# A fused gated cross-attention and expert layer: order of the first loads, statistics, queries and keys

### What does this kernel compute?

```python
q_hk = (hidden_q @ Wq.T).reshape(b, s, H, K)          # hidden_q = layernorm(x)
q_big = jnp.einsum('bshk,hkq->bshq', q_hk, w_kc_q)
kv_rope = kv_c * cos[None] + _rotate_half(kv_c) * sin[None]
q_r = jnp.einsum('bshq,hqr->bhsr', q_big, W_qr)
k_r = jnp.einsum('bld,hdr->bhlr', kv_rope, W_kr)
scores = jnp.einsum('bhsr,bhlr->bhsl', q_r, k_r)
attn = jax.nn.softmax(scores, axis=-1)
ctx_c = jnp.einsum('bhsl,bld->bhsd', attn, kv_rope)
ctx_lat = jnp.einsum('bhsd,hkd->bshk', ctx_c, w_kc_kv)
out = ctx_lat.reshape(b, s, H * K) @ Wo.T
...
x = x + tanh(g_xattn[0]) * out                         # then the expert part, on layernorm(x)
```

### Which lines change?

Four things move. Fold 0's second weight block (load_a) is loaded ahead of the constants, and the wait ahead of the weights of folds 1 and 2 is on the first context rows instead of the constants. In the prologue ACT instead of DVE copies fold 0's first product, the statistics of the second rows of x go ahead of the low parts of the first, the exponential table is loaded right after the second square root, and the queries of the first batch go ahead of its keys on PE, ACT and DVE; the matmuls on zeros are regrouped (34 become 15). In units 2 and 3 ACT instead of DVE does fold 2's two copies, the copy of transposed probabilities in unit 3 goes behind the exponentials, fold_r(2) goes ahead of the transposes, and in unit 2 the normalisation goes ahead of the low parts of the queries.

```diff
--- before.py
+++ after.py
@@ -246,12 +246,12 @@
 
             load_x(0)
             load_r(0)
+            load_a(0)
             sp.dma_start(con[:, :], consts).then_inc(s["con_loaded"], 16)
             load_ctx(0)
-            load_a(0)
             load_x(1)
             load_ctx(1)
-            sp.wait_ge(s["con_loaded"], 16)
+            sp.wait_ge(ctx_loaded[0], 16)
             for f in range(1, SLOTS):
                 load_r(f)
                 load_a(f)
@@ -422,19 +422,20 @@
                                      src.unsqueeze(2).to_broadcast([P, 2, EI]), ACT.Copy).then_inc(s["pick_made"], 1)
 
             deviation1(0)
+            copy_rT(0)
+            copy_F(0)
             for tt in range(NS):
                 split_nT_hi(tt, tt, "xT1", "xhi1")
-            copy_F(0)
             fold_hi(0)
             deviation1(1)
+            act.preload_act_table(ACT.Exp)
+            q0_hi(0, 0)
             K_split_hi(0)
-            q0_hi(0, 0)
             q0_hi(0, 1)
             copy_rT(1)
             for tt in range(NS, NT):
                 split_nT_hi(tt, tt, "xT1", "xhi1")
             copy_F(1)
-            act.preload_act_table(ACT.Exp)
             K_split_hi(1)
             q0_hi(1, 0)
             q0_hi(1, 1)
@@ -462,14 +463,18 @@
                     q_hi(1, 1)
                 if u == 3 and t:
                     copy_ctx(t - 1, 1)
-                if u and k >= 3:
+                if k == 3:
+                    copy_F(2)
+                if u and k > 3:
                     copy_probT(k - 2)
                 exponentials(k)
                 if k == UNITS + 2:
                     act.wait_ge(s["small_loaded"], 64)
                     copy(gate_hl[:, :, 0, :], gate_raw[:, :, :], "gate_hi")
                     nc.scalar.activation(gain[:, :], gain_raw[:, :], ACT.Tanh).then_inc(s["gain_done"], 1)
-                if k == 2 or u == 0 and k:
+                if k == 2:
+                    copy_rT(2)
+                if k == 2 or k == 3 or u == 0 and k:
                     copy_probT(k - 2)
                 if t == HP - 1 and u < 3:
                     first_weights_hi(u)
@@ -626,15 +631,14 @@
             dve.wait_ge(x_loaded[0], 16)
             variances(x_sb, range(0, NS), 1)
             normed_rows(x_sb, 0, range(0, NS), 1)
-            copy_rT(0)
+            dve.wait_ge(x_loaded[1], 16)
+            variances(x_sb, range(NS, NT), 1)
             for tt in range(NS):
                 split_nT_lo(tt, tt, "xhi1", "xlo1")
-            dve.wait_ge(x_loaded[1], 16)
-            variances(x_sb, range(NS, NT), 1)
             fold_lo(0)
             normed_rows(x_sb, 1, range(NS, NT), 1)
+            q0_lo(0, 0)
             K_split_lo(0)
-            q0_lo(0, 0)
             q0_lo(0, 1)
             for tt in range(NS, NT):
                 split_nT_lo(tt, tt, "xhi1", "xlo1")
@@ -659,8 +663,6 @@
                 ahead = u == 3 and EARLY <= t + 2 < HP
                 if ahead:
                     copy_rT(t + 2)
-                if k == 3:
-                    copy_rT(2)
                 if k == UNITS:
                     fold_lo(2)
                 if u == 1 and t:
@@ -679,17 +681,18 @@
                     q0_lo(1, 1)
                 if k == 1:
                     fold_lo(1)
-                if u == 2 and t + 1 < HP:
+                if u == 2 and t and t + 1 < HP:
                     q_lo(t + 1, 0)
                     q_lo(t + 1, 1)
-                if k == 3:
-                    copy_F(2)
                 if ahead:
                     copy_F(t + 2)
                 if u == 0 and EARLY <= t + 1 < HP:
                     fold_lo(t + 1)
                 if k:
                     normalise(k - 1)
+                if k == 2:
+                    q_lo(1, 0)
+                    q_lo(1, 1)
             normalise(ALL - 1)
             ctx_split_lo(HP - 1, 0)
 
@@ -996,22 +999,18 @@
             hold("zeros_made", 1)
             spin(8, 512)
             fold_r(0)
-            spin(3, P)
+            spin(1, 512)
+            fold_f(0)
             hold("con_loaded", 16)
             for tt in range(NS):
                 transpose_normed(tt, tt, "norm1", "xT1")
-            spin(5, 512)
-            fold_f(0)
-            spin(8, P)
             fold_a(0)
-            spin(3, 512)
+            spin(6, 512)
+            queries(0, 0)
             transpose_keys(0)
-            spin(3, P)
-            queries(0, 0)
-            fold_r(1)
-            spin(4, 512)
             for tt in range(NS, NT):
                 transpose_normed(tt, tt, "norm1", "xT1")
+            fold_r(1)
             fold_f(1)
 
             for k in range(ALL):
@@ -1024,6 +1023,7 @@
                     fold_a(1)
                 if k == 2:
                     queries(1)
+                    fold_r(2)
                 if k == 3:
                     fold_f(2)
                 if u == 3 and EARLY <= t + 2 < HP:
@@ -1041,8 +1041,6 @@
                         fold_b(HP - 1)
                 if u == 1 and t and t + 1 < HP:
                     queries(t + 1)
-                if k == 2:
-                    fold_r(2)
                 if k == 3:
                     fold_a(2)
                 if u == 2 and t:
```

### What does the profiler show before the change?

One profiled execution on the slowest core, in us unless ns is written; L12 is line 12 of the kernel. 1 busy time (PEld: TensorE's weight loads), 2 busy tenths in 40 slices (PEclk: granted clock), 3 DMA queues, 4 the chain that ended last, 5 costly groups with the idle time before them and its releaser, 6 DMA issues.

```text
span 296.0 us, 5346 instructions
## 1 busy us (share of the span) xinstructions
PE 286.4 (97%) x1882; PEld 236.0 (80%) x1882; DVE 228.1 (77%) x413; ACT 153.3 (52%) x310; POOL 67.3 (23%) x48
## 2 busy tenths in 40 slices
PE   8998999999999999999999899999999999999995
PEld 3876777777777776788888788888888888888895
DVE  4797696969696969653788978877787878877886
ACT  3586877777777778883555233223322333233310
POOL 1600000000000000240100443454344434443320
PEclk9999999999999999999999999999999999999999
DMA  7940404040301320121010644554455555544102
GB/s 225 308 104 1 128 3 128 2 128 2 128 0 47 128 89 0 28 81 55 0 55 18 189 141 143 170 175 136 150 159 170 138 156 156 177 154 143 43 0 71
DMA packets 14722, 30.56 MB, mean 103 GB/s; under 512 B 2352, under 2 KB 3504, under 8 KB 14704
## 3 DMA queue, kind: packets, MB, share of 16 engines
q1 hardware_dynamic: 14704, 30.32, 33.4%
HBM read 29.66 MB, written 0.66 MB: 102 GB/s over the span
## 4 chain that ended last, share of the span: by engine, by line
PE 86%; DVE 6%; ACT 5%; issue 2%; DVEq 0%
PE twin L1080 30%; PE twin L1131 15%; PE twin L965 9%; PE twin L952 8%; PE twin L937 5%; PE twin L984 4%; PE twin L938 4%; PE twin L905 3%; PE twin L994 2%; ACT prob L402 2%; PE twin L869 2%; PE twin L852 2%; PE twin L885 1%; DVE nmax L645 1%; DVE Q L788 1%
## 5 line engine op out<-in xcount | busy, mean ns | idle before, releaser
L315 POOL TENSOR_TENSOR ffn_lo<-ffn_raw,ffn_hi 128x768 fp32r<-128x768 f32 x33 | 60.9, 1846 | 181.9 <-ACT ffn_hi L351 181.9
L516 ACT ACTIVATE probT<-twin 128x512 f32<-128x512 f32 x32 | 19.1, 598 | 80.5 <-PE twin L1080 80.5
L1080 PE MATMUL twin<-nT_hi,ffn_hi 128*128 128x512 f32 (+1 forms) x144 | 54.5, 378 | 0.0
L1080 PE MATMUL twin<-nT_lo,ffn_hi 128*128 128x512 f32 (+1 forms) x144 | 54.2, 377 | 0.0
L1080 PE MATMUL twin<-nT_hi,ffn_lo 128*128 128x512 f32 (+1 forms) x144 | 54.2, 376 | 0.0
L1131 PE MATMUL twin<-ffn_hi,Q 128*128 128x256 f32 x264 | 51.7, 280 | 0.8 <-DVE Q L790 0.8
L783 DVE TENSOR_TENSOR prob<-probT 128x512 f32<-128x512 f32 x29 | 45.6, 1572 | 2.2
L351 ACT ACTIVATE probT<-twin 128x1024 f32<-128x1024 f32 x32 | 33.0, 1030 | 25.6 <-PE twin L952 25.4
L645 DVE TENSOR_REDUCE nmax<-twin 128x2 f32<-128x1024 f32 x32 | 39.1, 1221 | 8.7 <-PE twin L938 8.0
L402 ACT ACTIVATE prob<-twin,nmax 128x512 f32<-128x512 f32 x64 | 43.4, 689 | 3.3 <-DVE nmax L645 3.3
L1131 PEld LDWEIGHTS twin<-ffn_hi,Q 128*128 128x128 f32 x264 | 42.5, 188 | 2.7 <-DVE Q L790 1.0
(11 more groups left out here) (119 smaller groups left out, 388.9 us busy)
## 6 DMA issues: line engine op xcount, KB each, us to landing
ffn_raw<-in_w_experts SPq DMA_DIRECT2D x33, 384.0 KB, 3.4
probT<-routed SPq DMA_DIRECT2D x60, 128.0 KB, 2.9
raw_a<-in_w_fold_a SPq DMA_DIRECT2D x8, 320.0 KB, 4.5
raw_b<-in_w_fold_b SPq DMA_DIRECT2D x8, 320.0 KB, 3.3
ffn_raw<-in_w_fold_r SPq DMA_DIRECT2D x8, 288.0 KB, 3.9
x_sb<-in_x SPq DMA_DIRECT2D x2, 256.0 KB, 4.1
result<-normed SPq DMA_DIRECT2D x4, 128.0 KB, 1.8
ctx_sb<-in_ctx SPq DMA_DIRECT2D x2, 128.0 KB, 4.6
```

The costliest lines, as they stand in the source:

```text
L315: nc.gpsimd.tensor_tensor(ffn_lo[slot][:, :], ffn_raw[slot][:, :], ffn_hi[slot][:, :].bitcast(F32), ALU.subtract).then_inc(s["w_lo"], 1)
L1080: last = mm(dst[:, cols], w, y[:, c, cols], start=(n == 0), stop=(n == 3 * NC - 1))
```

### How long did it take before?

| what | value |
|---|---|
| time, median of 3 runs (lowest, highest) | 298.11 us (297.62, 298.12) |
| the profiled execution: time, span | 297.77 us, 296.0 us |
| PE busy | 286.4 us, 97% of the span |
| DVE, ACT, POOL busy | 228.1, 153.3, 67.3 us |
| mean granted TensorE clock | 0.999 of full |
| chain that ended last | PE 86%, DVE 6%, ACT 5%, issue 2% |

### What was expected?

PE was taken as the bound, nearly without gaps from about 33 us. Gains of 0.2 us in the prologue and 0.6 us in units 2 and 3 made 298.1 - 0.8 = 297.3 us, range 296.4 to 298.4.

### Faster or slower?

New time over old: 0.9941, so faster.

| | before | changed |
|---|---|---|
| time, median (lowest, highest) | 297.87 us (297.61, 298.12), 4 runs | 296.16 us (296.10, 296.19), 4 runs |
| ratio | | 0.9941, 95% interval 0.9929 to 0.9953 |
| span of the profiled execution | 296.0 us | 294.4 us |
| PE busy | 286.4 us | 284.7 us |
| mean granted clock | 0.999 | 1.000 |

The kernel became 1.7 us faster.

What follows compares the result with a forecast made beforehand.

Steps and rivals of the forecast that it cites:

- 0.2 us for the start: Prologue: only the table load's move out of ACT's path to the second keys would gain, 0.2 us of its 1.28 us.
- 0.6 us for the units: Units 2 and 3: first attention product near 28.5 instead of 29.05 us, transposes moving as much or slightly more; 0.6 us.
- the 8.3 us that the forecast took: Prologue: DVE's statistics of the second rows wait for x until 8.3 us.
- ACT would stop holding unit 3's exponentials: Unit 3: exponentials start near 25 us instead of being held until 26.7 us behind a copy waiting for PE's transposes.
- as much or slightly more: Transposes at 32.48 us, held by the next exponentials: move at least as far as the first attention product (29.05 to 28.5).
- the first queries start where they did, at 10.4 us: Prologue: DVE's statistics and low parts, begun when x lands, end at about 10.5 us, so the first queries gain nothing.
- if x lands earlier than 8.3 us, the prologue gives some tenths more: Prologue: an earlier landing of x would add some tenths of a us of gain, not counted in the 0.8 us sum.
- fold 0 would be ready about 1 us earlier: Prologue: fold 0's weights land earlier and ACT copies while DVE is busy; about 1 us earlier.
- about 10.5: Prologue: time in us at which DVE's statistics and low parts of the first rows and fold 0 end.
- The table load: forecast 0.2 us: Prologue, ACT: moving the 1.28 us load into an idle stretch gains 0.2 us, DVE being close behind.
- The warning about the clock: Prologue: fewer zero matmuls idle PE over 1 us, the clock falls, 1.5 us lost, 299.0 us; slower by over 0.2%: 0.17.

### Why was the prediction right in kind and too small?

**The main cause of the outcome.** The 1.7 us are two gains that add up, and both last to the end: from the queries of pair 2 (the third pair of heads, at 32 to 34 us) to the end it is 262.2 to 262.3 us in every trace, with PE busy nearly without gaps. The rearranged start alone gave 1.2 us (296.96 against 298.14 us, with units 2 and 3 as before), the edits of units 2 and 3 alone 0.8 us (297.30 against 298.14 us). The forecast had 0.2 us for the start and 0.6 us for the units. So the direction was forecast rightly, and the error is nearly all in the start. In the start the first queries came 0.8 us earlier in the traces (at 9.8 instead of 10.6 us): they no longer stand at the end of PE's own queue but wait for x, and x landed earlier than the 8.3 us that the forecast took.

**Units 2 and 3: the mechanism was right, the size 0.6 us was low.** The forecast was that ACT would stop holding unit 3's exponentials behind a chain through PE's transposes and a DVE copy. They moved from 26.73 to 24.29 us, 0.6 us of it by the earlier start. From the queries of pair 1 (at 18.5 to 19.6 us) to those of pair 2 it took 14.51 and 14.49 us in the two kernels with the old order, and 13.6 to 13.7 us in the six with the new one, whatever their start: 0.9 us. The forecast had followed the chain to the first attention product, where the same reckoning gives 0.7 us (9.82 to 9.14 us from the queries of pair 1). It said of the transposes behind it "as much or slightly more" and counted nothing for that; they had moved by 0.8 us and the queries of pair 2 by 0.9 us. DVE's part in it: with the normalisation ahead of the low parts, DVE no longer waits for ACT's high parts (it had been idle for 0.26 us there), and the 0.29 us copy is gone from it, so its next row maxima follow 0.56 us sooner beyond the shift of the unit (24.27 to 23.03 us, while the unit's ACT copies moved from 20.88 to 20.20).

**The start: the step that failed was "the first queries start where they did, at 10.4 us".** It was worked out as x's landing at 8.3 us plus 2.2 us of DVE work. The second number is nearly right: from the statistics to the first queries it took 2.04 us in the changed kernel (7.83 to 9.87), and 2.0 to 2.1 us in the other traces with the new order of work. The first was taken from one execution of a kernel whose first queries did not hang on x, and applied to one with another load order, whose first queries do. With the new load order and its wait, the statistics of x's second rows started at 7.69, 7.73 and 7.83 us; with the old load order at 7.92, 8.11, 8.31 and 8.32 us. The prediction did name this way out, "if x lands earlier than 8.3 us, the prologue gives some tenths more", and put nothing for it into the sum. That fold 0 would be ready about 1 us earlier was right (ACT copied its high part at 8.43 instead of 9.37 us).

That 10.39 us in the kernel before and the forecast's "about 10.5" are so close is chance, for the two have different causes. Before the change the first queries stood at the end of PE's own queue. The chain that ended last runs from 4.79 to 13.14 us through PE alone. Ahead of the first queries it is this (start, length; L994 are matmuls on zeros, L860 and L869 fold 0's second and third step, L918 transposes of keys, L905 the first queries; the chain counts a group from the end of the one before, so 10.58 stands for queries that start at 10.39 us):

```profile
6.54 1.08 PE twin L994 x5
7.62 0.24 PE twin L860 x2
7.86 0.45 PE twin L994 x8
8.31 1.02 PE twin L869 x8
9.33 0.65 PE twin L994 x3
9.98 0.44 PE twin L918 x4
10.42 0.17 PE twin L994 x3
10.58 0.77 PE twin L905 x6
```

Between fold 0's first step and the first queries PE is recorded as waiting for no transfer, and 2.6 us of that stretch are matmuls on zeros (2.35 us of them in the lines shown). DVE was idle for 0.49 us ahead of fold 0's low part, because its third step stood in the same queue. A second trace of this start looks the same and has the first queries at 10.82 us. So the first queries moved from about 10.6 us (mean of 10.39 and 10.82) to 9.8 us (mean of 9.74, 9.77 and 9.87), 0.8 us, where the forecast had nothing. Reckoned back from the median times by the distances that stay the same in the traces, it is from 10.8 to 9.8 us, an estimate; with up to 0.1 us behind the first queries that accounts for the 1.2 us.

Which of the changes in the start brought it was not separated. With the new work and the old loads the first queries were at 10.04 and 10.35 us, which would make it about half work and half loads, but these are two or three traces each. In the three traces with the new loads and their wait x's transfer is in the chain that ended last. In the two with the old loads that chain goes through fold 0's second block of weights, which came at 7.0 to 7.1 us, and the two paths end together. No run kept the order of work and took out only the matmuls on zeros.

**The table load: forecast 0.2 us, measured 0.0 to 0.1.** Put back alone it gave 296.32 us beside 296.16. The first exponentials stood at the same distance behind the first scores (3.17 and 3.18 us), the queries of pair 1 at 8.82 instead of 8.74 us behind the first queries. It is 1.28 us long and its move saved nearly nothing: with it gone, ACT stood idle for 1.09 us in its old place, waiting for PE. The Trainium skill, "ScalarE: Activation LUTs", section "What ACT_TABLE_LOAD costs", gives about 1283 ns for the instruction, and the trace agrees with 1.28 us; the length says nothing of what its place is worth.

**The warning about the clock did not come true for this kernel; a near one did show a lower clock.** The forecast's other side was that fewer matmuls on zeros let the granted clock fall. In the changed kernel it didn't (1.000 in the profile). With the old load order behind the same thinned-out matmuls, PE waited 0.9 us for fold 0's second block and was busy for 1.72 of 2.80 us around there instead of 2.58, and four of ten executions had a mean granted clock of 0.992 to 0.994. They took 1.5 to 2.2 us longer than the middle of the four at 1.000 (296.4 us). The two agree: the missing 0.007 of 296 us is 2.1 us; all at the lower of the two levels, 1.2 instead of 2.4 GHz, it was some 4 us long (an estimate). None of the 70 executions of the other kernels here whose clock is on record is under 0.997.

What made it fall is not shown. With five more matmuls on zeros in that place none of nine executions had such a clock. But that would come about by chance alone once in some 18 times, and the nine ran on another chip. And with the new load order but without the wait ahead of folds 1 and 2, PE waited nearly as long for the same block (0.85 us), and none of four executions fell. The profiled execution of the kernel in question was one at 1.000, so no trace shows when it fell. Where traces do hold a fall, in four of the eight, it comes in the last 1.3 us of the span, behind the last matmul, and costs nothing, as here in the kernel with the table load put back, whose mean is 0.998 (0.50, behind POOL's busy time, is the clock):

```profile
293.50:294.50 1.00, 0.00 (x0) 0.00 (x0) 0.00 (x0) 0.00 (x0) 0.00 (x0) 0.50 0.17 56
```

So a mean of 0.998 need not mean any loss. And how much of the gain is the loads' isn't shown by the times: with the old load order and the clock held, one kernel took 296.4 us (the four at 1.000) and the one with more zeros 297.20 us, against 296.16 us for the new order.

**What stays open.** Whether x lands earlier because the loads of folds 1 and 2 are let go at 7.2 instead of 5.6 us. With the wait taken out x landed at 8.46 us in the one trace, but the kernel took 296.25 us, no longer than with it; that trace is of the slowest of four executions. The Trainium skill, "DMA: Bandwidth & Descriptors", section "Queues, rings and completion order", says that each of the 16 engines consumes a row's descriptors in ring order, though a later one may finish its write before an earlier one. By that, transfers issued behind x's should hold it back little if at all. The time agrees, and the one landing doesn't.

### What carries over to other kernels?

Before moving work on an engine ahead of something that waits for a transfer, take the landing time from several executions and ask whether anything had depended on it. The first queries of this kernel follow x at 2.04 us in each trace with the new load order, so each tenth by which x lands earlier is worth up to a tenth of the kernel's time, until fold 0's path, which ended with x's in the old load order, is the later one. Where PE fills its waits with matmuls on zeros, count them again after each change of the load order, in several executions: a kernel with a wait of 0.9 us lost nothing in some executions and some 2 us in four of ten. Two starts that give the same time on paper need not have the same cause: before the change PE's own queue, filled with matmuls on zeros, set the first queries, and after it a transfer. And take the value of a moved instruction from what waits behind it, not from its length: 1.28 us of table load were worth 0.1 us at most, while the move of two copies of 0.28 us, with three small changes of order, was worth 0.9 us.

### What did the runs show of the hardware that was not expected?

A 256 KB transfer issued at 3.06 or 3.07 us in each of eight traces landed at times spread over 0.8 us (7.69 to 8.46 us for the first instruction behind it). The traces are of eight kernels with three load orders, so this is not all chance; the three with the same loads lie within 0.14 us.

The mean granted clock was 0.992 to 0.994 in four of ten executions of one and the same kernel and 1.000 in five of the others. In the one that was profiled, at 1.000, the longest wait of PE for fold 0's weights was 0.9 us. None of nine executions had such a clock with that wait filled down to 0.3 us, and none of four in a kernel with a wait of 0.85 us.

Once PE's last matmul was through, the granted clock fell to 0.50 of full, 1.2 instead of 2.4 GHz, in four of eight traces within the last 1.3 us of the span. Such a fall lowers the mean clock of an execution and costs no time.
